# An adapter layer with an fp8 feed-forward on eight cores: one own sequence and its corrections in the first chunk, three in the last

### What is the reference?

```python
# x (32, 128, 1024) f32; every sequence has one of 8 adapters of rank 16
H = einsum('btd,od->bto', x, W)
delta = einsum('btr,bor->bto', einsum('btd,brd->btr', x, A[idx]), Bm[idx]) * scalings[idx]
h = H + delta
amax_x, amax_w = max(abs(h)), max(abs(weight))          # over all 32 sequences
x_scale = amax_x / (448 * 0.8)
w_scale = maximum(amax_x, amax_w) / (448 * 0.8)
x_dq = (h / x_scale).astype(float8_e4m3fn) * x_scale    # weight in the same way
out = x + einsum('bsd,od->bso', x_dq, w_dq) + bias
```

### What does the change do?

Five things in one diff. The order of the sequences on a core is now: own sequence 0, the 28 others, own sequences 1 to 3. The 16 correction tiles of own sequence 0, and its products with `a_lo` and `b_lo`, run in the first chunk between the slices of W; `corr` has 48 tiles. The first pair of x and the first slice of W land in halves and the small constants are loaded from ScalarE's queue. x, W and `weight` lie in DRAM so that each transfer reads one contiguous block. The branch on the flag goes from behind tile 37, where it stood behind the step of the exact value, to behind tile 33, ahead of that step; the first turn of quantised rows goes from behind tile 54 to behind tile 46. The remainders of W, A and B are all made by VectorE in the first chunk.

```diff
-CORR_TURN = [BATCH, BATCH + 3, BATCH + 4, BATCH + 5]
+CORR_TURN = [None, BATCH, BATCH + 3, BATCH + 4]
-OUT_TURN = BATCH + 6
+OUT_TURN = BATCH + 5
-MASK_AT, SCREEN_AT, EXACT_XA_AT, SECOND_AT, VALUE_AT, PATH_AT, SPREAD_AT, FIRST_Q_AT, LAST_AT = (
-    10, 19, 20, 23, 36, 37, 39, 54, PER_CHUNK * TILES_PER_SEQ)
+MASK_AT, SCREEN_AT, EXACT_XA_AT, SECOND_AT, PATH_AT, VALUE_AT, SPREAD_AT, FIRST_Q_AT, LAST_AT = (
+    10, 19, 20, 23, 33, 36, 39, 46, (PER_CHUNK - 1) * TILES_PER_SEQ)
-BETWEEN = {(1, 1): ("w_lo 6",), (1, 3): ("w_lo 7",), (2, 0): ("a_lo",), (2, 1): ("b_lo",)}
-START = [... "x0 w0 w1 x1 w2 x2 x3 a w3 w4 w5 w6 w7 b".split()]
-W_BEFORE_A = 3
+START = [... "f0 w1 x1 w2 w3 x2 w4 w5 x3 w6 a w7 b".split()]
...
-                             x_t[c, :, 2 * p:2 * p + 2, :]).then_inc(x_landed[c % 2][p], 16)
+                             x_t[c, p, :, :, :]).then_inc(x_landed[c % 2][p], 16)
-                sp.dma_start(w_land[:, k, :], W[:, k, :]).then_inc(w_landed[k], 16)
+                sp.dma_start(w_land[:, k, :], W[k, :, :]).then_inc(w_landed[k], 16)
+                if what == "f":
+                    sp.dma_start(x_land[0][:, 0, :], x_t[0, 0, :, 0, :]).then_inc(x_first_landed, 16)
+                    sp.dma_start(w_land[:, 0, 0:HALF], W[0, :, 0:HALF]).then_inc(w_first_landed, 16)
+                    sp.dma_start(w_land[:, 0, HALF:D], W[0, :, HALF:D]).then_inc(w_landed[0], 16)
+                    sp.dma_start(x_land[0][:, 1, :], x_t[0, 0, :, 1, :]).then_inc(x_landed[0][0], 16)
...
+            def first_corr(k):
+                pe.wait_ge(first_x_lo_ready, k // 2 + 1)
+                pe.wait_ge(w_lo_ready, k + 1)
+                for _, hs in halves():
+                    nc.tensor.matmul(h_ps[0][:, hs], first_x_lo[:, k, :], w_hi[:, k, hs], start=False, stop=False)
+                    nc.tensor.matmul(h_ps[0][:, hs], x_hi[:, 0, k, 0:SEQ], w_lo[:, k, hs], start=False, stop=False)
+            for k in range(1, KT):
+                if k == KT - 1:
+                    ... a_times_x(0)
                 for j in range(last_seq):
                     w_times_x(0, j, k)
                 w_times_x(0, last_seq, k, [early])
+                first_corr(k - 1)
+            first_corr(KT - 1)
+            for j in range(last_seq):
+                b_times_xa(0, j)
+            pe.wait_ge(first_xa_lo_made, 1)
+            for k in range(KT):
+                w_times_x(0, last_seq, k, [late])
             b_times_xa(0, last_seq)
...
     # ScalarE, behind the split of chunk 1
+            act.wait_ge(h_ready, 1)
+            nc.scalar.activation(h_own[:, 0, :], h_ps[0][:, :], ACT.Copy).then_inc(part_saved, 1)
...
     # TensorE, behind the last chunk
-            corr(SECOND_AT, VALUE_AT)
-            pe.wait_ge(cand_value_ready, 1)
-            turn_column(cand_value[:, 0:1], side[0:1, HALF + P:HALF + 2 * P], cand_value_turned)
-            corr(VALUE_AT, PATH_AT)
+            corr(SECOND_AT, PATH_AT)
             pe.wait_ge(flag_ready, 1)
             many = pe.value_load(flag[0:1, 0:1], min_val=0, max_val=1)
             with pe.If(many == 1):
                 ...
-            corr(PATH_AT, SPREAD_AT)
+            corr(PATH_AT, VALUE_AT)
+            pe.wait_ge(cand_value_ready, 1)
+            turn_column(cand_value[:, 0:1], side[0:1, HALF + P:HALF + 2 * P], cand_value_turned)
+            corr(VALUE_AT, SPREAD_AT)
...
     # in the layout of the inputs
+        order = own[:1] + others + own[1:]
```

More of the change, by code:

```diff
@@ L65 @@
 LATE_AX = (1, OWN)
-BETWEEN = {(1, 1): ("w_lo 6",), (1, 3): ("w_lo 7",), (2, 0): ("a_lo",), (2, 1): ("b_lo",)}
-BETWEEN |= {(4 + k // 4, k % 4): (f"weight_max {k}",) for k in range(KT)}
+BETWEEN = {(4 + k // 4, k % 4): (f"weight_max {k}",) for k in range(KT)}
 BETWEEN |= {(6, j): (f"x_lo {2 * j}", f"x_lo {2 * j + 1}") for j in range(PER_CHUNK)}
-W_LO_EARLY = 6
-START = [(what[0], int(what[1:] or 0)) for what in "x0 w0 w1 x1 w2 x2 x3 a w3 w4 w5 w6 w7 b".split()]
-W_BEFORE_A = 3
+START = [(what[0], int(what[1:] or 0)) for what in "f0 w1 x1 w2 w3 x2 w4 w5 x3 w6 a w7 b".split()]
 TERM_GROUPS = 4
@@ L121, in adaln_ffn @@
     block_r = at("block_r", 175.25, [P, P], f32r)
+    first_x_lo = at("first_x_lo", 168, [P, KT, SEQ], f32r)
+    first_xa = at("first_xa", 172.5, [P, SEQ], f32)
+    first_xa_lo = at("first_xa_lo", 173, [P, SEQ], f32r)
     x_lo = at("x_lo", 144, [P, KT, N], f32r)
@@ L219, in adaln_ffn @@
     weight_landed = [sem(f"weight_landed_{k}") for k in range(KT)]
+    x_first_landed, w_first_landed, x_first_ready, w_first_ready = (
+        sem("x_first_landed"), sem("w_first_landed"), sem("x_first_ready"), sem("w_first_ready"))
+    first_x_lo_ready, first_xa_ready, first_xa_lo_made = (
+        sem("first_x_lo_ready"), sem("first_xa_ready"), sem("first_xa_lo_made"))
     a_landed, b_landed, small_landed, idx_landed = (
@@ L312, in _ @@
                     sp.dma_start(b_land[:, :], B).then_inc(b_landed, 16)
-                else:
+                elif what == "a":
                     sp.dma_start(a_land[:, :, :], A).then_inc(a_landed, 16)
[L315 to L318, removed]
             for c in range(1, CHUNKS):
@@ L413, in a_times_x @@
                 for k in range(KT):
+                    if k < KT - 1:
+                        nc.tensor.matmul(ax_ps, a_hi[:, k, :], x_hi[:, b, k, :], start=k == 0, stop=False)
                     if c == OWN:
                         pe.wait_ge(x_lo_ready, k + 1)
[L416 to L419, removed]
+                        nc.tensor.matmul(ax_ps[:, SEQ:N], a_lo[:, k, :], x_hi[:, b, k, SEQ:N], start=False, stop=False)
+                        nc.tensor.matmul(ax_ps[:, SEQ:N], a_hi[:, k, :], x_lo[:, k, SEQ:N], start=False, stop=False)
+                    elif c == 0:
+                        pe.wait_ge(first_x_lo_ready, k // 2 + 1)
+                        nc.tensor.matmul(ax_ps[:, 0:SEQ], a_lo[:, k, :], x_hi[:, b, k, 0:SEQ], start=False, stop=False)
+                        nc.tensor.matmul(ax_ps[:, 0:SEQ], a_hi[:, k, :], first_x_lo[:, k, :], start=False, stop=False)
+                last = nc.tensor.matmul(ax_ps, a_hi[:, KT - 1, :], x_hi[:, b, KT - 1, :], start=False, stop=True)
                 last.then_inc(ax_done, 1)
@@ L431, in b_times_xa @@
                     pe.wait_ge(b_hi_ready, 1)
-                if c == OWN:
-                    pe.wait_ge(xa_lo_made, 1)
+                if c == OWN and j or c == 0 and j == 0:
+                    if c:
+                        pe.wait_ge(xa_lo_made, 1)
+                    else:
+                        pe.wait_ge(first_xa_lo_made, 1)
+                        pe.wait_ge(b_lo_ready, 1)
+                    rest = xa_lo[:, tok(j)] if c else first_xa_lo[:, :]
                     for _, hs in halves():
                         nc.tensor.matmul(ps[:, hs], xa_hi[:, tok(j)], b_lo[:, hs], start=False, stop=False)
-                        nc.tensor.matmul(ps[:, hs], xa_lo[:, tok(j)], b_hi[:, hs], start=False, stop=False)
+                        nc.tensor.matmul(ps[:, hs], rest, b_hi[:, hs], start=False, stop=False)
                 for _, hs in halves():
@@ L443, in _ @@
             late, early = halves()
-            for k in range(KT):
-                if k == W_BEFORE_A:
+            def first_corr(k):
+                pe.wait_ge(first_x_lo_ready, k // 2 + 1)
+                pe.wait_ge(w_lo_ready, k + 1)
+                for _, hs in halves():
+                    nc.tensor.matmul(h_ps[0][:, hs], first_x_lo[:, k, :], w_hi[:, k, hs], start=False, stop=False)
+                    nc.tensor.matmul(h_ps[0][:, hs], x_hi[:, 0, k, 0:SEQ], w_lo[:, k, hs], start=False, stop=False)
+            pe.wait_ge(x_first_ready, 1)
+            pe.wait_ge(w_first_ready, 1)
+            for j in range(last_seq):
+                w_times_x(0, j, 0, [late])
+            pe.wait_ge(w_hi_ready, 1)
+            for j in range(PER_CHUNK):
+                w_times_x(0, j, 0, [early])
+            for k in range(1, KT):
+                if k == KT - 1:
+                    pe.wait_ge(x_hi_ready, PAIRS)
                     pe.wait_ge(a_hi_ready, 1)
+                    pe.wait_ge(a_lo_ready, 1)
                     a_times_x(0)
@@ L451, in _ @@
                     w_times_x(0, j, k)
-                    if k == KT - 1:
-                        b_times_xa(0, j)
                 w_times_x(0, last_seq, k, [early])
[L455 to L460, removed]
+                first_corr(k - 1)
+            first_corr(KT - 1)
+            for j in range(last_seq):
+                b_times_xa(0, j)
+            pe.wait_ge(first_xa_lo_made, 1)
+            for k in range(KT):
+                w_times_x(0, last_seq, k, [late])
             b_times_xa(0, last_seq)
             for c in range(1, CHUNKS):
-                if c == OWN:
-                    pe.wait_ge(a_lo_ready, 1)
-                    pe.wait_ge(b_lo_ready, 1)
                 if c not in LATE_AX:
@@ L471, in _ @@
                     turn = c * PER_CHUNK + j
[L473 to L476, removed]
```

(81 more changed lines are left out.)

20 lines of the change are left out of this document (10 added, 10 removed).

### What does the profiler show before the change?

How to read it: one execution, slowest core, us unless ns; L and a number is a source line. 1 busy time by engine, 2 the same in 40 slices (tenths; PEclk the granted TensorE clock), 3 DMA queues, 4 the chain that set the end, 5 groups by cost and what they waited for, 6 DMA issues and landing times.

```text
span 243.9 us, 2559 instructions; the slowest of 8 cores (237.4 to 243.9 us)
## 1 busy us (share of the span) xinstructions
PE 219.4 (90%) x990; PEld 171.0 (70%) x990; DVE 143.1 (59%) x204; ACT 107.6 (44%) x100; POOL 25.3 (10%) x19
## 2 busy tenths in 40 slices
PE   0095889999799999999999999999999997699995
PEld 0073668878588788788787777887887874487543
DVE  0001937298869328869879897524252635197683
ACT  2355657687751388845614753003141100095620
POOL 0000000012144033224000000000010010014000
PEclk9999999999999999999999999999999999689999
DMA  6999971917799918356155000000002030069965
GB/s 95 269 303 333 290 249 40 294 50 199 218 299 302 319 45 212 134 172 165 24 158 137 35 0 0 3 0 0 0 3 86 1 87 15 3 197 247 212 202 180
DMA packets 10672, 34.01 MB, mean 139 GB/s; under 512 B 1568, under 2 KB 2080, under 8 KB 10656
## 3 DMA queue, kind: packets, MB, share of 16 engines
q1 hardware_dynamic: 9792, 30.59, 42.7%
q0 software_dynamic: 864, 3.21, 6.0%
HBM read 31.70 MB, written 2.10 MB: 139 GB/s over the span
## 4 chain that ended last, share of the span: by engine, by line
PE 74%; DMA 9%; SPq 6%; DVE 4%; issue 4%; ACT 2%; DVEq 0%
PE h_ps L425 41%; PE h_ps L502 10%; DMA b_land<-in_B 7%; PE h_ps L438 6%; PE side L418 4%; PE h_ps L634 3%; SPq L304 3%; DMA cand_x<-in_x_rows,cand_row 2%; PE h_ps L573 2%; SPq L300 1%; DVE tok_max L838 1%; PE side L395 1%; PE h_ps L436 1%; PE h_ps L435 1%; PE side L416 1%
## 5 line engine op out<-in xcount | busy, mean ns | idle before, releaser
L425 PE MATMUL h_ps<-w_hi,x_hi 128*128 128x512 f32 x496 | 123.3, 399 | 13.2 <-ACT w_hi L683 13.2
L425 PEld LDWEIGHTS h_ps<-w_hi,x_hi 128*128 128x128 f32 x496 | 94.6, 191 | 33.4 <-issue 13.6
L838 DVE TENSOR_REDUCE tok_max<-h_ps 128x1 f32<-128x1024 f32 x27 | 32.8, 1221 | 25.4 <-PE h_ps L438 25.3
L665 ACT ACTIVATE x_hi<-x_land_even 128x1024 fp32r<-128x1024 f32 x16 | 16.7, 1058 | 22.5 <-DMA x_land_even<-in_x_t 19.7
L672 ACT ACTIVATE sq<-x_land_odd 128x2048 bf16<-128x2048 f32 x8 | 15.2, 1906 | 17.2 <-DVE sq_sum L844 17.1
L361 POOL TENSOR_TENSOR w_sq_sum<-w_sq_sum,w_sq 128x1152 bf16<-128x1152 bf16 x7 | 18.0, 2578 | 41.6 <-ACT w_sq L678 41.6
L502 PE MATMUL h_ps<-w_hi,x_lo 128*128 128x512 f32 x64 | 18.5, 425 | 3.6 <-issue 3.6
L438 PE MATMUL h_ps<-b_hi,xa_hi 128*128 128x512 f32 x62 | 19.2, 393 | 2.3 <-DVE xa_hi L818 1.4
L672 ACT ACTIVATE sq<-x_land_even 128x2048 bf16<-128x2048 f32 x8 | 15.2, 1906 | 12.7 <-DVE sq_sum L844 12.7
L418 PE MATMUL side<-x_hi,a_hi 128*128 128x512 f32 x64 | 17.3, 395 | 2.5 <-ACT a_hi L695 2.5
L665 ACT ACTIVATE x_hi<-x_land_odd 128x1024 fp32r<-128x1024 f32 x16 | 16.5, 1054 | 3.5 <-DMA x_land_odd<-in_x_t 3.5
(11 more groups left out here) (143 smaller groups left out, 216.6 us busy)
## 6 DMA issues: line engine op xcount, KB each, us to landing
x_land_even<-in_x_t SPq DMA_DIRECT2D x16, 512.0 KB, 6.8
x_land_odd<-in_x_t SPq DMA_DIRECT2D x16, 512.0 KB, 5.7
w_land<-in_W SPq DMA_DIRECT2D x8, 512.0 KB, 13.9
weight_f<-in_weight SPq DMA_DIRECT2D x8, 512.0 KB, 10.0
res<-in_bias SPq DMA_DIRECT2D x4, 512.0 KB, 7.6
res<-in_x_rows POOLq DMA_DIRECT2D x4, 512.0 KB, 8.3
out<-res SPq DMA_DIRECT2D x7, 256.0 KB, 2.9
a_land<-in_A SPq DMA_DIRECT2D x1, 512.0 KB, 13.7
```

The costliest lines, as they stand in the source:

```text
L425: nc.tensor.matmul(ps[:, hs], x_hi[:, c % 2, k, tok(j)], w_hi[:, k, hs], start=k == 0, stop=False)
L665: nc.scalar.activation(x_hi[:, c % 2, 2 * p:2 * p + 2, :], x_land[c % 2][:, 2 * p:2 * p + 2, :], ACT.Copy).then_inc(x_hi_ready, 1)
L838: nc.vector.tensor_reduce(tok_max[:, n:n + 1], h, AX.X, ALU.max, apply_absolute_value=True).then_inc(screened, 1)
```

### What were the times without the change?

| what | before |
|---|---|
| timed runs, us: median (lowest, highest) of 3 | 265.44 (249.13, 267.21) |
| the profiled execution's own time, us | 245.83 |
| its span, slowest core (eight cores 237.4 to 243.9), us | 243.9 |
| TensorE matmuls, busy | 219.4 us, 90%, x990 |
| VectorE / ScalarE / GpSimd busy | 59% / 44% / 10% |
| idle before the matmuls of `w_times_x` (L425), waiting for rounded W | 13.2 us |
| matmuls of `corr` (L502), share of the chain that ended last | 10% |
| HBM | 31.70 MB read, 139 GB/s over the span |
| mean granted clock, core 7 | 0.986 |

### What happened to the run time?

Change in run time: -2.9%.

| what | before | after |
|---|---|---|
| timed runs, us: median (lowest, highest) of 4 | 257.28 (248.12, 267.21) | 241.62 (240.87, 241.71) |
| the profiled execution's own time, us | 245.83 | 241.60 |
| its span, slowest core, us | 243.9 | 239.8 |
| spans of the eight cores, us | 237.4 to 243.9 | 236.5 to 239.8 |
| TensorE matmuls, busy | 219.4 us, x990 | 221.7 us, x1006 |

The ratio of the times is 0.9712, 95% interval 0.9664 to 0.9759: 2.9% faster.

The account below looks back on a forecast made before the run. TensorE was taken to bound the kernel nearly everywhere, except in the first chunk and behind the last. The sum 2.0 - 1.8 - 1.2 - 3.4, a 4.4 us gain, led to 243.5 us, range 240 to 262.

Parts of the forecast that it names:

- Moving the branch forward only reorders it; its 3.60 us without work and the slower matmuls stay.: Behind the last chunk, at the branch: 3.60 us without work and slower matmuls after it stay wherever the branch goes.
- TensorE fills the 6.5 us from spread to quantised rows with 7 tiles instead of 15 ... 3.4 us gained.: Behind the last chunk: TensorE waits about 1.4 us, second rows turn at 224 instead of 227.5, gaining 3.4 us.
- Most is absorbed: chunk 1 starts about 2 us later.: First chunk: added 7.4 us of matmuls and some 2 us more mostly absorbed by 2.5 us earlier start, 4.5 us idle.
- Last chunk and chunk 1: Smaller products save about 1.8 us in the last chunk; an unmade remainder of W saves 1.2 us in chunk 1.
- The strongest way to the other side: First-chunk corrections held up, end gaps lower the clock: 6 us more, near 251; slower by over 2% had 0.08.

### Why was the prediction right in its range and wrong in its cause?

The main cause of the measured 2.9% is the place of the branch. On the kernel before, moving the branch alone gave 241.04 us in its one comparable run, in place of 248.5, and 237.2 us in place of 243.05 on the median core (of the cores with a mean granted clock over 0.93, which is meant by "core" in this part); the changed kernel has 241.62 and 238.6. All the rest of the change together adds nothing to that: contiguous inputs gain, the moved corrections cost as much or more. The branch is enough for the whole gain, but not needed for all of it: the changed kernel with its branch put back took 243.68 us, still 4.8 below before.

The prediction was 243.5 us (240 to 262) from a gain of 4.4 us, "just under 2%", with 0.46 for faster by over 2% and 0.46 for no difference. The time, 241.62, is in the range, and between the two profiled executions the gain is indeed 4.2 us (245.83 to 241.60). That is luck. On their slowest cores chunk 1 started 4.4 us later instead of 2, and from the end of the last chunk to the end of the kernel it took 6.1 us less (66.2 to 60.1) instead of 3.4, and the two errors cancel. The timed runs gained 7.

- **"Moving the branch forward only reorders it; its 3.60 us without work and the slower matmuls stay."** This step failed. The idle time at the branch went from 2.2 us on the median core (3.6 on the slowest) to 0.5 (0.29). The prediction took it for the price of the branch; it is what is left of a latency, and it only shows where TensorE has no work in hand. From the moment at which VectorE has written the last thing that TensorE waits for ahead of the branch to the first matmul behind the branch it is 4.3 to 5.2 us in both kernels, on all their cores. Before, that last thing was the exact value, and 1.3 to 2.5 us of matmuls were left to run. Now it is the flag, which is written some 4 us earlier, and the matmuls left take 4.1 us; the packets of the instruction queue come while TensorE is busy. With the branch put back into the changed kernel 1.9 us of idle time came back, and 2.1 us of time. With branch and spread five and two tiles later in the kernel before, so that 4.3 us of matmuls were left, the idle time at the branch fell to a median of 0.5 us too, though a second one of 0.7 us, unexplained, followed it: what is left to run decides, not on which side of the exact value the branch stands. The Trainium skill ("Runtime: NRT & Kernel Launch", section "Instruction fetch mechanics") says that a taken branch to code outside the window held forces a fetch before execution goes on; the trace agrees, with 2.0 to 3.6 us of idle time in the kernel before. The Trainium skill also has a queue of 64 instructions for TensorE ("Advanced Engine Details and Errata", "Engine Queue Depths"); that the sequencer leads the array is seen here by the fetch, which starts 2.3 us before the array runs dry at 205.49 us; how far it can lead no run here shows.
- **The clock behind the idle time.** Not in the sum at all. Behind the idle time the granted clock was 0.59 and 0.56 in two stretches of 4 us on the slowest core, and the 15 tiles between the spread of the maximum and the first turn of quantised rows took 8.74 us; on a core of the kernel with only the branch moved, at 1.00, they took 7.05. In the timed runs of before nearly every core lost more: a mean clock near 0.97 against 0.993 after. A trace of the kernel with only the layout changed shows a form of it: a second stretch, at 0.81 up to the end, on four of six cores, and these took 27.2 to 27.6 us from the first turn to the end instead of 23.5. That the timed runs of before lost their time in this way is argued from their mean clocks; they have no trace. It would explain why the timed gain (7.0 us) is larger than the profiled one (4.2). What sets off this second stretch is open: the changed kernel with the branch put back has the idle time and keeps a mean clock of 0.98 or more, perhaps since TensorE there waits for rows anyway.
- **"TensorE fills the 6.5 us from spread to quantised rows with 7 tiles instead of 15 ... 3.4 us gained."** Right for the first turn, too much for the end. The 6.5 us hold (209.67 to 216.15), and from spread to first turn it went from 8.8 to 6.9 us on the median core, where 2.2 less were forecast. But the second turn came only 2.8 us earlier behind the spread instead of 3.5, and the end 1.9 us instead of 3.4. And most of that is the branch's as well: with the branch alone moved, and all 15 tiles there, the first turn comes after 7.3 us, since at the full clock the 15 tiles nearly fit. The moved tiles leave a hole of 3.1 us in their place, and from the last chunk to the end the changed kernel is only some 0.3 us shorter than the one with the branch alone (59.9 and 60.2 us, medians of the cores).
- **"Most is absorbed: chunk 1 starts about 2 us later."** Too small. It started 4.4 us later on the slowest cores, 5.9 on the median core, and that with contiguous inputs, which alone make it start 2.3 us earlier: the move costs over 8 us there. TensorE does start earlier, at 9.4 us instead of 11.4 on the median core, but its matmuls take about 0.42 us or more each until 14.6 us, and until 15.1 before: the head start is mostly spent at half rate. The forecast put it down to the half loads; the kernel before with contiguous inputs and whole loads starts as early, at 8.8 us.
- **Contiguous inputs** were priced at nothing. In the changed kernel they are worth 5.0 us (246.58 us with the old layout), since its first chunk needs W faster; without the move they are worth 1.5 us on the median core.
- **Last chunk and chunk 1**, 1.8 and 1.2 us: measured 1.6 (25.8 to 24.1 us from its first matmul to its last) and 0.9 (25.3 to 24.3 us from the first matmul of chunk 1 to the last two before chunk 2). Right.
- The strongest way to the other side, corrections held up in the first chunk, did come about in part with the old layout (246.58 us), and would have eaten most of the gain; the contiguous inputs that came in the same change prevented it.

The parts overlap. In the changed kernel with its branch put back, TensorE waits for rows behind the spread, and a late start or a low clock there is hidden. So the shares depend on the order in which one takes the parts. Open are the exact cost of the move with contiguous inputs (the kernel with branch and inputs changed but without the move has 235.7 us on its only eight cores at the higher clock, against 238.6) and the share of the half loads at the start, which was not tried alone.

### What carries over to other kernels?

Ahead of a branch on data, ask when the last thing that the engine waits for there is written, the flag of the branch among them, and how much of its own work is then still to run. Here the matmuls behind the branch came 4.2 to 5.2 us after that moment, so with 4.1 us of work in hand the fetch cost 0.3 to 1.1 us, and with 1.3 to 2.5 us it cost 2.0 to 3.6. An idle time on the chain marked "issue" is not a fixed price; ask what the engine had in hand when it came to it, and add what its clock does afterwards. Work moved out of the end to a start that is bound by loading pays only if TensorE was truly idle there at full clock, and only if the end is not then bound by a chain of other engines.

### What did the runs show of the hardware?

- From the writing of the last value that TensorE waited for to its first matmul behind a taken branch over a long block it was 4.2 to 5.2 us on 49 of 50 cores, in seven kernels; the first packet of the instruction queue q8 came 1.8 to 2.9 us into it. The idle time was what TensorE's work in hand left of that: 1.9 to 3.6 us with 1.3 to 2.6 us of work, 0.2 to 1.1 us with 4.1 us.
- Behind idle times of 1.9 to 3.6 us there the granted clock fell to 0.50 (1.2 GHz) on most cores, on six of eight in the kernel before; behind idle times of 0.2 to 1.1 us it stayed at 1.00 (2.4 GHz).
- With only the layout changed, four of six cores went to a steady granted clock of 0.81 for the last 27 us or so, with TensorE busy throughout, and took 27.2 to 27.6 us over work that the other two did in 23.5.
- Inputs of 512 KB whose 128 rows of 4 KB lie 16 or 32 KB apart in DRAM, read by all eight cores at once, came at 246 GB/s in a stretch in which contiguous ones came at 328 GB/s, with the DMA engines busy in both; in another stretch both came at 345 or more.
- At the start the matmuls took 0.42 us or more up to about 18 us on the slowest core of the changed kernel. The record of the clock has its first entry there, at 18.2 us, and the views print 1.00 for the time without one; matmul durations, not that figure, tell when TensorE is at its full rate.
